# An attention and feed-forward block: the prologue in another order

## The edit

GpSimd no longer writes the rows of ones of stacks 1 to 3; ScalarE does, by copies of a broadcast value. VectorE forms the SiLU of the conditioning ahead of the first normalisation, and TensorE transposes the first batch ahead of the modulation matmuls. Statistics of batches 2 and 3 and their deviations come earlier (`RSTD` and `VAR` have two buffers), the gates move from the prologue to step 1 of iteration 0, the rotation of batch 2 moves behind the second of batch 0's maxima, two first-pass steps of batch 1 go ahead of `turn_max`, and two of the six copies into the first stack are issued by ScalarE.

```diff
-PE_AT = dict(..., gates=2)
+PE_AT = dict(..., gates=3)
@@ block.sync, stack
-                    if max(qp, kp) == last:
+                    if max(qp, kp) == last and not (b.known == 0 and j in SHARED):   # SHARED = (4, 5)
@@ block.gpsimd
-                wait(pool, xhat_ready, b.known)
-                pool.tensor_tensor(VAR[:, :], MEANVAR[:, b.pair, :, 1], CONST[:, 1, 0:TILES], ALU.add).then_inc(var_ready, 1)
+                wait(pool, xhat_ready, b.known - 1)
+                pool.tensor_tensor(VAR[:, b.pair, :], MEANVAR[:, b.pair, :, 1], CONST[:, 1, 0:TILES], ALU.add).then_inc(var_ready, 1)
...
             deviation(Batch(0, 1))
-            row_ones(1)
             deviation(Batch(0, 2))
...
             rotate_and_split(Batch(0, 1))
-            row_ones(2)
             rotate_and_split(Batch(0, 2))
-            constants(0)
-            constants(1)
+            split_max(Batch(0, 0))
+            for r in range(RING):
+                constants(r)
             pool.memset(NOROW[:, :], 0.0).then_inc(norow_set, 1)
-            split_max(Batch(0, 0))
-            row_ones(3)
-            constants(2)
-            constants(3)
             iteration(Batch(0, 0))
@@ block.scalar
-            for n in range(PROLOGUE):
-                modulate(Batch(0, n))
-                copy_v(Batch(0, n))
-                if n == 1:
-                    copy_modulation()
-            modulate(Batch(0, PROLOGUE))
+            def row_ones(r):
+                act.wait_ge(one_set, 2)
+                for n in range(2):
+                    half = ST[r][:, :, n, :].bitcast(f32)
+                    ins = act.activation(half, ONE[:, n:n + 1].unsqueeze(2).to_broadcast([LANES, HEADS // 2, SEQ // 2]), ACT.Copy)
+                ins.then_inc(row_ones_set[r], 1)
+            def share_of_stack(j, parts):
+                b = Batch(0, 0)
+                act.wait_ge(parts, 1)
+                qp, kp = PRODUCTS[j]
+                src = QKP[b.pair][:, :, :, :].rearrange("p a c t -> p (a c) t")[:, qp:PARTS + kp + 1:PARTS + kp - qp, :]
+                act.dma_start(ST[b.slot][j:LANES:SLOTS], src).then_inc(stack_ready[b.slot], 16)
+            modulate(Batch(0, 0))
+            row_ones(1)
+            copy_v(Batch(0, 0))
+            modulate(Batch(0, 1))
+            share_of_stack(4, part2)
+            copy_v(Batch(0, 1))
+            copy_modulation()
+            share_of_stack(5, part3)
+            modulate(Batch(0, 2))
+            row_ones(2)
+            copy_v(Batch(0, 2))
+            row_ones(3)
+            modulate(Batch(0, 3))
@@ block.vector, iteration and prologue
-                    if b.known == 0 and s == 3:
+                    if b.known == 0 and s == 1:
+                        gates()
+                    if b.known == 0 and s == 4:
                         signs()
...
             measure(first)
-            normalise(first)
             dve.wait_ge(c_exp, 1)
             ... three SILU instructions ...
+            normalise(first)
             modulation_first()
             measure(second)
             normalise(second)
             dve.wait_ge(rope_loaded, 16)
             turn_q(first)
+            measure(third)
             turn_k(first)
             sum_parts(first)
-            measure(third)
+            measure(fourth)
             normalise(third)
             rest_part(first)
+            third_part(first)
             ... EYEB copy ...
-            third_part(first)
             turn_q(second)
             turn_k(second)
-            measure(fourth)
             normalise(fourth)
-            gates()
-            turn_q(third)
-            turn_k(third)
             for j in range(STEPS):
                 maxima(first, j)
+                if j == 1:
+                    turn_q(third)
+                    turn_k(third)
@@ block.tensor
-            pe.wait_ge(mod_loaded, 32)
-            pe.wait_ge(silu_step, 3)
-            modulation((0, 1))
...
                 turn_x(b)
                 if n == 0:
+                    pe.wait_ge(mod_loaded, 32)
+                    pe.wait_ge(silu_step, 3)
+                    modulation((0, 1))
                     pe.wait_ge(wqk_loaded, 32)
...
-            turn_x(Batch(0, PROLOGUE))
-            for j in range(STEPS):
-                if j == 1:
-                    pe.wait_ge(mod_copied, 1)
-                for a in (1, 0):
-                    scores_for_max(Batch(0, 0), j, a)
+            first_pass(0, range(0, 1))        # scores_for_max of these pairs, a = 1 and 0
+            pe.wait_ge(mod_copied, 1)
+            first_pass(0, range(1, 3))
+            turn_x(Batch(0, PROLOGUE))
+            first_pass(0, range(3, STEPS))
+            first_pass(1, range(0, 2))
             turn_max(Batch(0, 0))
-            for j in range(LEAD):
-                for a in (1, 0):
-                    scores_for_max(Batch(0, 1), j, a)
+            first_pass(1, range(2, LEAD))
             iteration(Batch(0, 0))
```

More of the change, by code:

```diff
@@ L13 @@
 PRODUCTS = [(0, 0), (0, 1), (0, 2), (1, 0), (1, 1), (2, 0)]
+SHARED = (4, 5)
 SLOTS = 8
@@ L27 @@
 FIRST_X = 4
-PE_AT = dict(qk=0, values=(3, 5, 7), last_values=1, turn_y=2, turn_y_back=3, v=4, turn_max=5, out=6, turn_x=7, gates=2)
+PE_AT = dict(qk=0, values=(3, 5, 7), last_values=1, turn_y=2, turn_y_back=3, v=4, turn_max=5, out=6, turn_x=7, gates=3)
 ACT_AT = dict(copy_ot1=1, copy_yt=3, copy_v=4, copy_ot0=5, copy_mt=5, modulate=7, f_mod=7)
@@ L109, in adaln_block @@
         CONST = sb("CONST", [LANES, 3, GROUP])
-        RSTD = sb("RSTD", [LANES, TILES])
-        VAR = sb("VAR", [LANES, TILES])
+        RSTD = sb("RSTD", [LANES, 2, TILES])
+        VAR = sb("VAR", [LANES, 2, TILES])
+        ONE = sb("ONE", [LANES, 2])
         SCALER = sb("SCALER", [LANES, TILES])
@@ L176, in adaln_block @@
         npart_set = sem("npart_set")
-        ones_set, row_ones_set, eyeb_set = sem("ones_set"), sem("row_ones_set"), sem("eyeb_set")
+        ones_set, eyeb_set, one_set = sem("ones_set"), sem("eyeb_set"), sem("one_set")
+        row_ones_set = [sem(f"row_ones_set{n}") for n in range(RING)]
         c_exp, silu_step, mod_ready, mod_step = sem("c_exp"), sem("silu_step"), sem("mod_ready"), sem("mod_step")
@@ L268, in stack @@
                 if b.known is not None and b.known < RING and last == 0:
-                    sp.wait_ge(row_ones_set, 2 * (b.known + 1))
+                    sp.wait_ge(row_ones_set[b.known], 1)
                 for j, (qp, kp) in enumerate(PRODUCTS):
-                    if max(qp, kp) == last:
+                    if max(qp, kp) == last and not (b.known == 0 and j in SHARED):
                         src = QKP[b.pair][:, :, :, :].rearrange("p a c t -> p (a c) t")[:, qp:PARTS + kp + 1:PARTS + kp - qp, :]
@@ L332, in _ @@
         def _(pool):
+            for n, value in enumerate((0.0, TWO_BF16_ONES)):
+                pool.memset(ONE[:, n:n + 1], value).then_inc(one_set, 1)
             for n, value in enumerate((-0.5, EPS, -1.0)):
                 pool.memset(CONST[:, n, :], value)
-            def row_ones(r):
-                pool.memset(ST[r][:, :, 0, :].bitcast(f32), 0.0).then_inc(row_ones_set, 1)
-                pool.memset(ST[r][:, :, 1, :].bitcast(f32), TWO_BF16_ONES).then_inc(row_ones_set, 1)
             def constants(r):
@@ L348, in deviation @@
                 pool.wait_ge(stats_ready, b.known + 1)
-                wait(pool, xhat_ready, b.known)
-                pool.tensor_tensor(VAR[:, :], MEANVAR[:, b.pair, :, 1], CONST[:, 1, 0:TILES], ALU.add).then_inc(var_ready, 1)
+                wait(pool, xhat_ready, b.known - 1)
+                pool.tensor_tensor(VAR[:, b.pair, :], MEANVAR[:, b.pair, :, 1], CONST[:, 1, 0:TILES], ALU.add).then_inc(var_ready, 1)
                 pool.wait_ge(var_ready, b.known + 1)
-                pool.tensor_tensor(RSTD[:, :], VAR[:, :], CONST[:, 0, 0:TILES], ALU.pow).then_inc(rstd_ready, 1)
+                pool.tensor_tensor(RSTD[:, b.pair, :], VAR[:, b.pair, :], CONST[:, 0, 0:TILES], ALU.pow).then_inc(rstd_ready, 1)
             def normalise(b):
@@ L358, in normalise @@
                 mv = MEANVAR[:, b.pair]
-                pool.tensor_tensor(VAR[:, :], mv[:, :, 1], CONST[:, 1, 0:TILES], ALU.add).then_inc(ln_step, 1)
+                pool.tensor_tensor(VAR[:, b.pair, :], mv[:, :, 1], CONST[:, 1, 0:TILES], ALU.add).then_inc(ln_step, 1)
                 xs = X[:, b.known, :, :] if b.known is not None else X[:, bass.ds(b.number(), 1), :, :].rearrange("p o t e -> p (o t) e")
@@ L363, in normalise @@
                 wait(pool, ln_step, b.count(3, 1 - 3 * FIRST_X))
-                pool.tensor_tensor(SCALER[:, :], VAR[:, :], CONST[:, 0, 0:TILES], ALU.pow).then_inc(ln_step, 1)
+                pool.tensor_tensor(SCALER[:, :], VAR[:, b.pair, :], CONST[:, 0, 0:TILES], ALU.pow).then_inc(ln_step, 1)
                 wait(pool, ln_step, b.count(3, 3 - 3 * FIRST_X))
@@ L454, in h_low @@
                                    FHHI[:, :].bitcast(f32), ALU.subtract).then_inc(f_hlo, 1)
-            row_ones(0)
```

(43 more changed lines are left out.)

## The computation

```python
mod = (_silu(c) @ wmod).reshape(16, 6, 1, -1)
sa, ca, ga, sb, cb, gb = (mod[:, n] for n in range(6))
ga = (2 * (ga >= 0) - 1) * jnp.maximum(jnp.abs(ga), 0.25)      # gb the same
h = _layernorm(x) * (1 + ca) + sa
x = x + ga * attention(h)     # q, k turned by a rope table; softmax(q k / sqrt(8)) v; output weights
h = _layernorm(x) * (1 + cb) + sb
x = x + gb * ffn(h)           # three layers 256 -> 512 -> 512 -> 128 with weights +1 and -1
```

## Where the time went without the edit

| | before |
|---|---|
| median time | 372.17 us |
| profiled execution, its own time | 372.18 us |
| its span in the trace | 370.4 us |
| PE, DVE, ACT, POOL busy over the span | 88%, 77%, 61%, 48% |
| chain that ended last, by engine | PE 61%, DVE 20%, issue 10%, ACT 6% |
| costliest group | maxima (L752) 154.8 us, 1220 ns each |

### One profiled run, no edit

How to read it: one execution, slowest core, us unless ns; L and a number is a source line. 1 busy time by engine, 2 the same in 40 slices (tenths; PEclk the granted TensorE clock), 3 DMA queues, 4 the chain that set the end, 5 groups by cost and what they waited for, 6 DMA issues and landing times.

```text
span 370.4 us, 8799 instructions
## 1 busy us (share of the span) xinstructions
PE 325.0 (88%) x2937; PEld 201.2 (54%) x2937; DVE 284.1 (77%) x473; ACT 226.2 (61%) x448; POOL 178.4 (48%) x281
## 2 busy tenths in 40 slices
PE   2853589999999999999999998787999999999995
PEld 2630244455454554554554554333578788888883
DVE  2889799898898888888998988991656766676552
ACT  2210167777777777877878878778735454545442
POOL 4569536856846757757657746423011331133100
PEclk9985599999999999999999999999999999999999
DMA  6834125244143143143242243000000000000000
GB/s 178 267 100 116 39 87 160 53 106 107 47 108 97 48 112 92 44 119 81 56 122 63 76 122 92 10 2 9 1 3 0 28 28 28 4 24 28 29 30 28
DMA packets 39677, 25.38 MB, mean 69 GB/s; under 512 B 4048, under 2 KB 39264, under 8 KB 39520
## 3 DMA queue, kind: packets, MB, share of 16 engines
q1 hardware_dynamic: 39616, 24.99, 25.4%
q10 hardware_dynamic: 32, 0.01, 0.0%
HBM read 5.06 MB, written 2.11 MB: 19 GB/s over the span
## 4 chain that ended last, share of the span: by engine, by line
PE 61%; DVE 20%; issue 10%; ACT 6%; POOL 1%; DMA 1%; DVEq 1%; ACTq 0%; POOLq 0%
PE OT L1089 10%; DVE NMAX L752 9%; PE S L1199 8%; PE S L1200 8%; PE S L1059 7%; PE P L1022 4%; PE P L1119 3%; PE S L1189 2%; PE P L1208 2%; PE P L1034 2%; PE P L1209 2%; PE S L1190 2%; ACT HT L520 2%; PE S L1047 2%; DVE BN L671 2%
## 5 line engine op out<-in xcount | busy, mean ns | idle before, releaser
L752 DVE TENSOR_REDUCE NMAX<-S 128x4 f32<-128x1024 f32 x128 | 154.8, 1220 | 22.6 <-PE S L1047 19.3
L547 ACT ACTIVATE PT<-S 128x512 f32<-128x512 f32 x256 | 139.5, 600 | 27.9 <-PE S L1059 27.7
L1047 PE MATMUL S<-ST 64*128 64x256 bf16 x512 | 79.6, 284 | 10.6 <-DVE NMAX L752 10.5
L1059 PE MATMUL S<-ST 64*128 64x256 bf16 x512 | 81.9, 274 | 4.5 <-ACT PT L547 3.8
L1089 PE MATMUL OT<-PT,VS 128*32 128x256 f32 x1024 | 68.5, 385 | 0.0
L863 DVE SCALAR_TENSOR_TENSOR LO<-S,HI 128x512 fp32r<-128x512 f32 x64 | 41.6, 686 | 32.5 <-ACT HI L605 31.7
L1059 PEld LDWEIGHTS S<-ST 64*128 64x128 bf16 x512 | 34.6, 95 | 39.4 <-ACT PT L547 27.7
L605 ACT ACTIVATE HI<-S 128x512 fp32r<-128x512 f32 x60 | 32.8, 604 | 35.5 <-PE S L1200 35.5
L1199 PE MATMUL S<-HI,W 128*128 128x512 f32 x128 | 51.4, 401 | 0.0
L1200 PE MATMUL S<-LO,W 128*128 128x512 f32 x128 | 50.4, 394 | 0.0
L1047 PEld LDWEIGHTS S<-ST 64*128 64x128 bf16 x512 | 33.6, 96 | 17.5 <-DVE NMAX L752 15.5
(11 more groups left out here) (120 smaller groups left out, 470.1 us busy)
## 6 DMA issues: line engine op xcount, KB each, us to landing
ST<-QKP SPq DMA_DIRECT2D x96, 128.0 KB, 2.5
SWAPPED<-TURNED SPq DMA_DIRECT2D x52, 64.0 KB, 2.0
out<-OUT SPq DMA_DIRECT2D x8, 256.0 KB, 2.2
X<-in_x SPq DMA_DIRECT2D x1, 1024.0 KB, 7.9
ST<-MROW SPq DMA_DIRECT2D x16, 64.0 KB, 2.0
GA<-gate_rows SPq DMA_DIRECT2D x1, 1024.0 KB, 4.5
ST<-NOROW SPq DMA_DIRECT2D x12, 64.0 KB, 2.1
ROPE<-in_rope SPq DMA_DIRECT2D x1, 512.0 KB, 4.8
```

The lines of the kernel that those rows point to most:

```text
L547: act.activation(PT[:, h % (2 * QUAD), :, :], S2[h % 2][:, :, :], ACT.Exp).then_inc(exp_ready, 1)
L752: dve.tensor_reduce(NMAX[:, b.pair, :, :, j].rearrange("p t a -> p a t"), S1[j % 2][:, :, :, :], AX.X, ALU.max, negate=True).then_inc(max_ ...
L1047: ins = pe.matmul(S1[j % 2][:, a, t, :], rows[:, 0, t * LANES:(t + 1) * LANES], rows[:, 1, :], start=True, stop=True)
L1059: ins = pe.matmul(S2[h % 2][:, t, :], rows[:, 1, t * LANES:(t + 1) * LANES], rows[:, 0, :], start=True, stop=True)
```

## A guess before measuring

VectorE and the chain feeding it were taken to bound the kernel; -5.2 (earlier maxima) - 0.8 (batch 1's maxima uninterrupted) + 1.3 (gates in iteration 0) = -4.7 us, giving 367.5 us, range 365.6 to 370.2.

## Measured

The kernel now needs 1.5% less time.

The changed kernel took 367.07 us (median of 4 executions) against 372.15 us; the ratio is 0.9845 with a 95% interval of 0.9826 to 0.9864, so it is about 1.5% faster. The other three took 366.37, 366.72 and 367.42 us.

What follows compares the result with a forecast made beforehand.

Steps and rivals of the forecast that it cites:

- a start about 6 us earlier: Prologue: batch 0's maxima end 5.2 us earlier, and batch 1's maxima running through give perhaps 0.8 us more.
- the three reasons given for the earlier start: Before the maxima: GpSimd's stack fills beside the second normalisation (1.90 us), a deviation ahead on GpSimd, gates from 24.66 to 28.3.
- The chain to the first maxima: Prologue: values' projection of batch 2 ends near 22.3 us, not 23.98; maxima start near 23.0, end near 33.4, 5.2 us earlier.
- Batch 0's first part: GpSimd in the prologue: reached at 12.5 us instead of 15.36, once no deviation stands ahead of it.
- the third part: GpSimd in the prologue: estimated about 2.5 us earlier than before.
- The term that was mis-sized: VectorE, batch 1's maxima: they run through instead of waiting 2.4 us for the turn, perhaps 0.8 us gained.
- The gates in iteration 0: VectorE, busy 12.79 of 13.40 us there: six operations added at about 1.3 us, not 3.6, with GpSimd mostly idle.
- the fills: Prologue: the second normalisation takes 1.90 us beside GpSimd's writes to the stack, which ScalarE now makes.
- the deviation ahead of batch 0's first part: GpSimd in the prologue: it held that work until 15.36 us, although the turned k is there at 12.9.
- ScalarE's in-order wait for part 3: Prologue: with a DMA issue it holds batch 2's modulation; in the slower case, start gains under 3 us, time 373.5 us.

## Looking back

### Why the prediction was right

The forecast of 367.5 us, a start about 6 us earlier less what the gates cost in iteration 0, met a measured 367.07 us (366.72 us without the one long execution). The places where the time is won and lost were right; one term was too small, two of the three reasons given for the earlier start carry little or nothing, and two waits of VectorE that matter were not named.

- **The main cause** is the order of work between VectorE, GpSimd and TensorE in the prologue, in two places. First, the statistics of batches 2 and 3 are measured early, so GpSimd's deviations are ready when VectorE needs them: two waits of 1.1 us go, and two normalisations run beside less GpSimd work (1.54 to 0.88 us and 2.51 to 1.55 us). Second, behind batch 0's maxima GpSimd splits them at once and TensorE already scores batch 1, so that VectorE does not stop for 2.38 us. The kernel before with only these two orders was 5.03 us ahead of it in a late iteration (227.21 against 232.24 us), where the whole change is 5.51 us ahead. Its time was 368.5 us, about three quarters of the gain: in its profiled execution a further 1.4 us went behind that point, where TensorE's granted clock was 0.83 for 10 us. In the changed kernel, undoing the early statistics alone cost 1.3 us, undoing the order behind the maxima alone 2.65 us at the start of iteration 0; they do not add up to 5.5, since the changed kernel's VectorE idles 2.9 us in front of the maxima, and this slack hides a part of the first.
- **The chain to the first maxima** was forecast well: the last projection ahead of them at 22.3 us (it ended at 22.67), maxima from 23.0 to 33.4 us (23.07 to 33.42). Batch 0's first part was forecast at 12.5 us and came at 13.31, since VectorE had to wait until 11.53 us for the load of x before it could measure the third batch; the third part, forecast 2.5 us earlier, came 1.9 us earlier (16.66 against 18.59 us). The forecast did not say at which clock TensorE would run the projections of batch 2: they took 4.06 us at 0.59 of full speed, and in another execution of the same order they ended at 21.76 us, so that a part of the agreement is luck.
- **The term that was mis-sized** is what batch 1's uninterrupted maxima give: 0.8 us forecast. The lead grew from 5.2 us at the end of batch 0's maxima (38.60 to 33.42) to 6.9 us at iteration 0's projections (45.48 to 38.59), so it measured 1.7 us. The forecast let the shifted scores follow the maxima by 5.2 us as before; they followed by 4.2 us (33.42 to 37.63), which is 1.0 of the 1.7 us, and the projections followed them by 1.0 us instead of 1.7. In the kernel before, scores of batch 1 stood ahead of both on TensorE, each waiting for one of batch 1's maxima, which began again only at 40.97 us.
- **The gates in iteration 0** were priced at 1.3 us, and the stretch from the rotation to the end of that iteration grew by 1.26 us. Of the other kernels traced, two with the gates in this stretch took 12.4 us for it as well (12.38 us in the changed kernel), and two with the gates in the prologue took 11.12 us, as the kernel before; three more with the gates in it took 12.9 to 17.3 us, with TensorE's granted clock at 0.57 to 0.79 for 4 to 8 us in or near it. The six operations take 0.9 us there (43.37 to 44.29) against 3.6 us in the prologue: GpSimd, though busy 8.64 of 13.40 us in the window that the forecast read, is idle just then (37.8 to 45.75 us). With the measured terms the sum is -5.2 - 1.7 + 1.3 = -5.6 us, and the span fell by 5.5.
- **Three delays go, the prediction said: the fills, the deviation ahead of batch 0's first part, the gates.** Only the second carries weight, as a part of the early statistics: with these undone, the first part and the last projection came 1.6 and 1.3 us later. The forecast did not name VectorE's own two waits for the deviations. With the fills put back on GpSimd the maxima started at 22.91 us, not later than 23.07; two of the three times compared were 369.0 us all the same, and the traced one of them lost its time from 50 us on, at granted clocks of 0.79 and 0.78. With the gates put back alone the kernel took 367.2 us, 0.5 us more than the change's 366.72; with the gates' move alone on the kernel before it took 372.5 us at best and gained nothing, because GpSimd came to the split only at 37.8 us.
- **ScalarE's in-order wait for part 3** was named as what holds the projections of batch 2. That held: without these waits the projections ran in 2.41 us at a granted clock of 1.00 and not in 4.06 us at 0.59, and the maxima started at 21.91 us, 1.2 us earlier. A part of this is the clock of one execution, as the same order of TensorE's work up to there started them at 22.38 us in another. "TensorE: Matmul & The Clock Gate" in the Trainium skill, section "What's actually happening", describes the throttled clock as the resting state and activity as what releases it; the two traces agree, with 1.08 us of idle time ahead of the fast projections and 1.88 us ahead of the slow ones. In the execution with 22.38 us the idle time was 1.18 us, and the projections began at full speed and fell to half within the stretch (0.65 over its 3.60 us).

### What to carry to other kernels

In a pipeline's start, look for the engine that does a short step for another one (here 0.9 us of deviations on GpSimd) and give it its input one stage early; the cost is a second small buffer. Where one engine's result passes through two others before it is used, put that hand-over ahead of all work that can wait (constants, zero rows), and give the first engine work of the next batch meanwhile. An operation that fills a long stretch of the busiest engine need not be worth moving: follow what the engine would wait for next, since the gates' 3.6 us bought nothing alone and 0.5 us in the changed kernel. Look at all executions before keeping such a move: moved alone, the gates made seven of ten executions 5 to 7 us longer than the shortest.

### What the runs showed of the hardware that was not expected

The size of VectorE's contention with GpSimd depends on the operation. `tensor_scalar` from and to SBUF took 0.60 us for a pair when GpSimd was still and 1.90 us beside its fills; the small gate operations took 0.17 to 0.19 us and up to 1.25 us; a maximum, which reads PSUM, took 1.21 us beside GpSimd's rotation (29.5 to 38.6 us in the kernel before) and 1.19 to 1.22 us with GpSimd idle (41.8 to 45.6 us in the changed one). The "GPSIMD Engine Reference" of the Trainium skill, section "Specifications", says that GpSimd's SBUF interfaces are shared with VectorE and that the contention is with two-port modes or two SBUF inputs. The rows agree for the product of two SBUF inputs (`GATE<-MOD,GATE`: 0.19 us with GpSimd idle, 1.18 us beside its rotation) and for the PSUM reads spared; in which mode the slowed `tensor_scalar` ran, no trace shows.

Contention and clock can chain. In the profiled execution with the order behind the maxima undone, windows in iteration 0 read (length, busy us and instructions of PE, PEld, DVE, ACT and POOL, then PEclk, the DMA share and GB/s):

```profile
46.00:50.00 4.00, 3.53 (x27) 1.56 (x28) 2.98 (x8) 1.47 (x4) 2.22 (x5) 0.57 0.39 84
...
58.00:62.00 4.00, 4.00 (x28) 1.82 (x28) 1.74 (x3) 1.90 (x4) 0.00 (x0) 0.50 0.35 87
```

and VectorE's and TensorE's timelines there:

```profile
51.13 1.13 DVE L737 TENSOR_SCALAR SIGN<-SIGN 128x2 f32<-128x2 f32 x1
52.30 1.18 DVE L739 TENSOR_TENSOR SIZE<-SCALE,SIGN 128x2 f32<-128x2 f32 x1
...
57.08 0.62 PE L1069 MATMUL S<-ST 64*128 64x256 bf16 x4 [3.21 <-DVE NMAX L773]
```

TensorE fell to half clock (0.57 in the first window), VectorE came late to its tiny operations on two columns, and these now ran beside GpSimd's rotation: 4.96 us for the block of nine, against 2.00 us before and 2.45 us after. TensorE then idled 3.21 us and was at half clock again for the next 4 us. The same kernel took 369.34 us in its shortest execution.

The long executions come with the gates in iteration 0. Moving the gates alone on the kernel before made seven of ten executions over 5 us longer than the shortest, where none of 19 executions of the kernel before beside them was over 1.3 us longer. Over all six kernels with the gates in iteration 0, the changed one among them, it is 21 of 36; over the three with the gates in the prologue it is none of 45, of which 37 are of the kernel before. That the small operations colliding with GpSimd lead there, as in the trace above, is argued from one execution. Why the clock fell in some executions of a kernel and not in others is open.
